# Sums over states on 32-column tiles, context of four heads at a time, and new orders of work, in a kernel with a selective scan, attention and experts

### What does this kernel compute?

```python
dA = jnp.exp(d_t[..., None] * As)                        # scan: 4 paths x 96 channels x 16 states
h = h * dA + (d_t * u_t)[..., None] * B_t[:, :, None, :]
y = jnp.einsum('bkcn,bkn->bkc', h, C_t)                  # the sum over states
...
attn = jax.nn.softmax(scores, axis=-1)                   # 12 heads of 16 channels, 256 tokens
out = jnp.einsum('bhqk,bkhd->bqhd', attn, v)             # the context
...
x = x + gelu(x @ mlp_w1 + mlp_b1) @ mlp_w2 + mlp_b2
moe_out = moe_out + comb[..., e:e + 1] * (gelu(xm @ exp_w1[e] + exp_b1[e]) @ exp_w2[e] + exp_b2[e])
```

### What does the change do?

The channels of a group are renumbered, so that group g holds 8 of the 32 channels of column tile g % 3. Its sum is a matmul with 32 output columns into that tile, in place of one with 96. The context waits for two pairs of heads and computes four heads at four column tiles at once, so it comes three times an attention and not six; a third `probs` buffer holds the pair that comes between. In the blocks after OPENING the buffers of delta and delta_x serve as two more state buffers. All tables of all blocks are new; those of the sums and fillers of TensorE in FIRST and STEADY are shown.

```diff
-        sel = sb("sel", [128, INNER + GROUPS - 1])
+        sel = sb("sel", [128, 32 + DEEP - 1])
...
-        probs = [sb(f"probs{i}", [128, 2, 2, TOKENS]) for i in range(2)]
+        probs = [sb(f"probs{i}", [128, 2, 2, TOKENS]) for i in range(3)]
...
             if opening:
-                states += [buf[:, :, :, :].rearrange("p j t q -> p (j t) q") for buf in probs]
+                states += [buf[:, :, :, :].rearrange("p j t q -> p (j t) q") for buf in probs[0:2]]
+            else:
+                states += [delta_all[:, :, :], delta_x_all[:, :, :]]
...
-                        first = GROUPS - 1 - g
+                        first, row = DEEP - 1 - g // SIDE_BY, 32 * (g % SIDE_BY)
                         for paths in (slice(0, 2 * TOKENS), slice(2 * TOKENS, 4 * TOKENS)):
-                            mm = nc.tensor.matmul(py[0:INNER, :], sel[:, first:first + INNER],
+                            mm = nc.tensor.matmul(py[row:row + 32, :], sel[:, first:first + 32],
                                                   flat(states[g % held])[:, paths],
-                                                  start=False, stop=(g == GROUPS - 1), skip_group_check=True)
+                                                  start=False, stop=(g >= GROUPS - SIDE_BY),
+                                                  tile_position=(0, row), skip_group_check=True)
...
-                        def context(u):
-                            pe.wait_ge(p_done[l], u + 1)
-                            if u in (2, 4):
-                                pe.wait_ge(ctx_scaled[l], u // 2)
-                            for j in range(2):
-                                head = 2 * u + j
+                        def context(ht):
+                            pe.wait_ge(p_done[l], 2 * ht + 2)
+                            if ht:
+                                pe.wait_ge(ctx_scaled[l], ht)
+                            for head in range(QUAD * ht, QUAD * (ht + 1)):
...
-                            if u >= 1:
-                                context(u - 1)
+                            if u in (2, 4):
+                                context(u // 2 - 1)
...
 FIRST "PE":
-        (1, "projected"): [("y_sum", 0), ("y_sum", 1)],
-        (1, 0): [("keep_busy", 2), ("y_sum", 2)],
-        (1, 1): [("keep_busy", 10), ("keep_busy", 1), ("y_sum", 3)],
-        (1, 2): [("keep_busy", 4), ("keep_busy", 6), ("y_sum", 4)],
-        (1, 4): [("y_sum", 5)],
-        (1, 5): [("y_sum", 6), ("y_sum", 7), ("y_sum", 8), ("keep_busy", 3), ("keep_busy", 3)],
-        (1, 6): [("y_sum", 9), ("keep_busy", 1)],
+        (0, 11): [("keep_busy", 5)],
+        (0, "spread"): [("keep_busy", 19)],
+        (0, "output"): [("keep_busy", 30)],
+        (1, "projected"): [("keep_busy", 12), ("y_sum", 0), ("keep_busy", 15)],
+        (1, 1): [("y_sum", 1), ("y_sum", 2)],
+        (1, 2): [("y_sum", 3), ("y_sum", 4), ("keep_busy", 13)],
+        (1, 4): [("y_sum", 5), ("y_sum", 6)],
+        (1, 7): [("y_sum", 7), ("y_sum", 8), ("y_sum", 9)],
+        (1, 10): [("keep_busy", 1), ("y_sum", 11), ("keep_busy", 10)],
...
 STEADY "PE":
-        (1, "turned"): [("ffn_up", 3, 0), ("ffn_down", 1, 1), ("keep_busy", 5), ("y_sum", 0)],
-        (1, "projected"): [("ffn_down", 2, 0), ("keep_busy", 1), ("y_sum", 1)],
-        (1, 4): [("y_sum", 5), ("y_sum", 6)],
-        (1, 6): [("y_sum", 8), ("y_sum", 9), ("keep_busy", 1)],
+        (1, "projected"): [("y_sum", 0), ("y_sum", 1), ("ffn_up", 3, 0)],
+        (1, 4): [("ffn_down", 2, 1), ("y_sum", 4), ("ffn_up", 3, 1), ("y_sum", 5)],
+        (1, 6): [("keep_busy", 6), ("ffn_up", 3, 2), ("y_sum", 6), ("y_sum", 7)],
+        (1, 8): [("keep_busy", 11), ("ffn_up", 4, 1), ("y_sum", 9), ("ffn_up", 4, 2)],
+        (1, 10): [("y_sum", 10), ("y_sum", 11), ("y_norm",)],
```

More of the change, by code:

```diff
@@ L27 @@
 GROUPS = INNER // PACK
+SIDE_BY = INNER // 32
+DEEP = GROUPS // SIDE_BY
 GN_GROUP = WIDTH // 32
@@ L55 @@
     "PE": {
[L56 to L70, removed]
+        (0, "turned"): [("x_turn",), ("group_sums",)],
+        (0, "projected"): [("in_proj",)],
@@ new lines @@
+        (0, 1): [("keep_busy", 7)],
+        (0, 3): [("x_dbl", 0), ("x_dbl", 1), ("dt", 0), ("dt", 1), ("keep_beside", 9), ("spread_delta", 0)],
+        (0, 4): [("keep_beside", 1), ("spread_delta_x",), ("spread_delta", 1)],
+        (0, 5): [("spread_delta", 2), ("spread_delta", 3)],
+        (0, 6): [("y_sum", 0), ("spread_delta", 4)],
+        (0, 8): [("y_sum", 1), ("spread_delta", 5), ("y_sum", 2)],
+        (0, 9): [("spread_delta", 6)],
+        (0, 10): [("y_sum", 3)],
+        (0, 11): [("spread_delta", 7), ("y_sum", 4), ("spread_delta", 8), ("y_sum", 5)],
@@ L71 @@
+        (1, 0): [("spread_delta", 9)],
+        (1, 2): [("y_sum", 6), ("spread_delta", 10), ("y_sum", 7)],
+        (1, 4): [("spread_delta", 11)],
+        (1, 5): [("y_sum", 8)],
+        (1, 6): [("y_sum", 9)],
+        (1, 10): [("y_sum", 10), ("keep_beside", 4)],
+        (1, 11): [("y_sum", 11)],
+        (1, "context"): [("keep_beside", 2), ("y_norm",)],
+        (1, "output"): [("y_turn",), ("y_out",)],
     },
     "DVE": {
-        (0, "turned"): [("x_turn",), ("group_sums",), ("in_proj",), ("silu",), ("x_dbl", 0), ("x_dbl", 1), ("dt", 0)],
@@ L74 @@
[L74 to L79, removed]
+        (0, 1): [("x_turn",)],
+        (0, 2): [("group_sums",)],
+        (0, 3): [("in_proj",)],
@@ new lines @@
+        (0, 5): [("silu",), ("x_dbl", 0), ("x_dbl", 1)],
+        (0, 7): [("dt", 0), ("dt", 1), ("softplus", 0), ("softplus", 1)],
+        (0, 11): [("softplus_log",)],
+        (0, "context"): [("scan", 0)],
+        (1, "projected"): [("scan", 1)],
+        (1, 0): [("scan", 2), ("scan", 3)],
+        (1, 3): [("scan", 4)],
+        (1, 5): [("scan", 5), ("scan", 6)],
+        (1, 7): [("scan", 7), ("scan", 8), ("scan", 9)],
+        (1, 10): [("scan", 10), ("scan", 11), ("y_copy",), ("y_norm",)],
@@ L80 @@
+        (1, "spread"): [("y_turn",), ("y_out",)],
     },
     "ACT": {
[L82 to L86, removed]
+        (0, 0): [("in_proj",), ("x_dbl", 0)],
@@ L87 @@
+        (0, 3): [("x_dbl", 1)],
+        (0, 8): [("softplus", 0), ("softplus", 1), ("softplus_log",)],
+        (0, 10): [("decays", 0), ("decays", 1)],
+        (0, "context"): [("decays", 2), ("decays", 3)],
+        (1, 0): [("decays", 4)],
+        (1, 6): [("decays", 5)],
+        (1, 8): [("decays", 6), ("decays", 7), ("decays", 8)],
+        (1, 9): [("decays", 9)],
+        (1, "context"): [("decays", 10)],
+        (1, "output"): [("decays", 11)],
     },
     "POOL": {
-        (0, "projected"): [("group_sums",), ("silu",)],
@@ L90 @@
[L90 to L94, removed]
+        (0, 0): [("group_sums",), ("silu",)],
+        (0, 2): [("times_C", 0), ("times_C", 1)],
+        (0, 3): [("times_C", 2)],
+        (0, 7): [("times_C", 3), ("times_C", 4)],
@@ L95 @@
+        (0, 10): [("times_C", 5)],
+        (0, "spread"): [("times_C", 6)],
+        (1, 3): [("times_C", 7)],
+        (1, 4): [("times_C", 8), ("times_C", 9)],
+        (1, 7): [("times_C", 10)],
+        (1, 9): [("times_C", 11), ("y_norm",)],
+        (1, 10): [("y_out",)],
     },
@@ L99 @@
     "PE": {
-        (0, "turned"): [("keep_busy", 10), ("x_turn",), ("keep_busy", 6), ("group_sums",)],
+        (0, "turned"): [("keep_busy", 5), ("x_turn",), ("keep_busy", 6), ("group_sums",)],
         (0, "projected"): [("in_proj",)],
         (0, 4): [("x_dbl", 0)],
[L103 to L109, removed]
-        (1, "projected"): [("y_sum", 0), ("y_sum", 1)],
-        (1, 0): [("keep_busy", 2), ("y_sum", 2)],
-        (1, 1): [("keep_busy", 10), ("keep_busy", 1), ("y_sum", 3)],
-        (1, 2): [("keep_busy", 4), ("keep_busy", 6), ("y_sum", 4)],
-        (1, 3): [("keep_busy", 2)],
-        (1, 4): [("y_sum", 5)],
-        (1, 5): [("y_sum", 6), ("y_sum", 7), ("y_sum", 8), ("keep_busy", 3), ("keep_busy", 3)],
-        (1, 6): [("y_sum", 9), ("keep_busy", 1)],
[L118 to L121, removed]
+        (0, 5): [("x_dbl", 1)],
+        (0, 7): [("dt", 0)],
+        (0, 9): [("dt", 1)],
+        (0, 11): [("keep_busy", 5)],
[4 more added lines that the diff above has]
+        (1, 2): [("y_sum", 3), ("y_sum", 4), ("keep_busy", 13)],
+        (1, 3): [("keep_busy", 5)],
+        (1, 4): [("y_sum", 5), ("y_sum", 6)],
+        (1, 7): [("y_sum", 7), ("y_sum", 8), ("y_sum", 9)],
+        (1, 8): [("y_sum", 10)],
+        (1, 10): [("keep_busy", 1), ("y_sum", 11), ("keep_busy", 10)],
+        (1, 11): [("y_norm",)],
+        (1, "context"): [("y_turn",), ("y_out",)],
     },
@@ L127 @@
         (0, 4): [("x_dbl", 0)],
[L128 to L143, removed]
+        (0, 5): [("x_dbl", 1)],
+        (0, 7): [("dt", 0)],
+        (0, 10): [("dt", 1), ("softplus", 0)],
+        (0, "context"): [("softplus", 1)],
+        (0, "spread"): [("softplus_log",)],
+        (1, "turned"): [("scan", 0)],
+        (1, "projected"): [("scan", 1), ("scan", 2)],
+        (1, 0): [("scan", 3), ("scan", 4)],
```

(262 more changed lines are left out.)

117 lines of the change are left out of this document (27 added, 90 removed).

### What does the profiler show before the change?

The page is one execution under the profiler, slowest core; times in us unless marked ns, Lnnn a source line. Parts: engine busy times, 40 slices in busy tenths (PEclk is TensorE's granted clock), DMA queues, the critical chain, the costliest instruction groups (busy, mean ns, idle before and its releaser), DMA issues. The chain is left out here.

```text
span 786.6 us, 9131 instructions
## 1 busy us (share of the span) xinstructions
PE 658.3 (84%) x3358; PEld 413.9 (53%) x3358; DVE 520.4 (66%) x986; ACT 312.8 (40%) x580; POOL 193.2 (25%) x158
## 2 busy tenths in 40 slices
PE   5989667957867779968699789968799799898897
PEld 2234235434323565646256565745356567776597
DVE  2879637669997476677998466767998446543211
ACT  2344112334431233745553133745643325473141
POOL 3559630313542100022433100023432100000000
PEclk9799966768999897989989979989989999999999
DMA  6376920376770000484860000485760000000000
GB/s 123 39 172 156 300 69 0 39 173 163 183 179 1 10 1 1 64 217 108 182 166 1 20 0 0 69 211 118 183 153 4 7 1 1 1 1 11 0 1 11
DMA packets 26642, 61.70 MB, mean 78 GB/s; under 512 B 4928, under 2 KB 12752, under 8 KB 26608
## 3 DMA queue, kind: packets, MB, share of 16 engines
q1 hardware_dynamic: 26608, 61.26, 34.3%
HBM read 53.52 MB, written 3.54 MB: 73 GB/s over the span
## 5 line engine op out<-in xcount | busy, mean ns | idle before, releaser
L1964 POOL TENSOR_TENSOR state<-state,C_rows 128x1024 f32<-128x1024 f32 x42 | 108.8, 2591 | 151.2 <-DVE state L1464 99.3
L1006 PE MATMUL py<-state,sel 128*96 128x512 f32 x168 | 93.7, 689 | 28.0 <-POOL state L1964 27.9
L1079 PE MATMUL pd<-w_dn,act 128*128 128x192 f32 x480 | 88.1, 337 | 4.0 <-ACT act L1844 3.0
L1079 PEld LDWEIGHTS pd<-w_dn,act 128*128 128x128 f32 x480 | 81.2, 197 | 9.7 <-ACT act L1844 5.0
L1063 PE MATMUL pu<-fT,w_up 128*128 128x256 f32 x180 | 62.8, 433 | 4.3 <-ACT act L1844 4.3
L916 PE MATMUL py<-identb 128*32 128x512 bf16 x220 | 66.3, 433 | 0.0
L1006 PEld LDWEIGHTS py<-state,sel 128*96 128x96 f32 x168 | 27.6, 180 | 71.8 <-POOL state L1964 39.6
L1939 POOL TENSOR_TENSOR norm_rstd<-norm_var,half 128x2 f32<-128x2 f32 x20 | 14.0, 698 | 208.9 <-DVE norm_var L1277 208.9
L1464 DVE TENSOR_TENSOR_SCAN state<-decay,dx_rows 128x512 f32<-128x512 f32 x48 | 64.3, 1380 | 0.8
L1844 ACT ACTIVATE act<-pu,b_up 128x256 f32<-128x256 f32 x90 | 37.8, 472 | 61.4 <-PE pu L1067 60.9
L1814 ACT ACTIVATE decay<-d_rows,a_neg 128x255 f32<-128x255 f32 x96 | 41.0, 501 | 32.9 <-DMA d_rows<-delta_dram 32.8
(11 more groups left out here) (295 smaller groups left out, 1252.8 us busy)
## 6 DMA issues: line engine op xcount, KB each, us to landing
dx_rows<-delta_x_dram SPq DMA_DIRECT2D x41, 512.0 KB, 5.3
d_rows<-delta_dram SPq DMA_DIRECT2D x36, 512.0 KB, 6.6
d_rows<-delta_x_dram SPq DMA_DIRECT2D x6, 512.0 KB, 5.3
w_dn<-exp_w_dram SPq DMA_DIRECT2D x1, 2304.0 KB
B_rows<-xdbl SPq DMA_DIRECT2D x4, 512.0 KB, 7.0
C_rows<-xdbl SPq DMA_DIRECT2D x4, 512.0 KB, 10.7
delta_x_dram<-delta_x SPq DMA_DIRECT2D x4, 384.0 KB, 3.4
w_up<-exp_w_dram SPq DMA_DIRECT2D x1, 1536.0 KB
```

Source lines behind the costliest of these rows:

```text
L1006: mm = nc.tensor.matmul(py[0:INNER, :], sel[:, first:first + INNER], flat(states[g % held])[:, paths], start=False, stop=(g == GROUPS - 1) ...
L1079: mm = nc.tensor.matmul(pd[:, WIDTH * tl:WIDTH * (tl + 1)], act[e % 2][:, m, 128 * tl:128 * (tl + 1)], w_dn[:, e, m, :], start=(m == 0), s ...
L1964: nc.gpsimd.tensor_tensor(now, now, C_rows[:, :], ALU.mult).then_inc(sc_done, 1)
```

### How fast was the old version?

| | before |
|---|---|
| time, median of 3 runs (lowest to highest) | 781.6 us (778.33 to 784.48) |
| the profiled execution: its own time, its span | 788.4 us, 786.6 us |
| TensorE busy (matmuls) | 658.3 us, 84% |
| VectorE busy | 520.4 us, 66% |
| ScalarE busy | 312.8 us, 40% |
| GpSimd busy | 193.2 us, 25% |
| mean granted TensorE clock | 0.894 of full speed |
| sums over states (L1006), busy | 93.7 us |
| context (L1227), busy | 49.6 us |
| fillers (L916), busy | 66.3 us |

### Did it help?

The edit saved 5.2% of the run time.

| | before | after |
|---|---|---|
| time, median of 4 runs (lowest to highest) | 782.34 us (778.33 to 784.48) | 740.69 us (739.32 to 742.85) |
| the profiled execution: its own time, its span | 788.4 us, 786.6 us | 742.85 us, 741.1 us |
| TensorE busy, not busy in the span | 658.3 us, 128.3 us | 608.1 us, 133.0 us |
| mean granted TensorE clock | 0.894 | 0.899 |

The ratio of the times is 0.9476, 95% interval 0.943 to 0.9522: 5.2% faster, 41.65 us by the medians. The spans of the two profiled executions differ by more, 45.5 us, because the profiled execution of before was a slow one, 6.1 us above the median.

A forecast was written before the change was run, and what follows sets the result against it. The prediction took TensorE, rarely free, to bound the kernel. Some 18 us from the context and 21 us from overlapping sums made a bound of 39 us; half kept, 19 us, gave 762 us, range 737 to 787 us.

The forecast's parts named there:

- The row of 0.42 us: Context of two heads on TensorE: one 256-column record lasts 0.42 us, 8 records 1.06 us, so two column tiles already run side by side.
- I keep half, 19 us: Where sums run, VectorE's 64 of 80 us does not shrink; part of TensorE's 39 us gain becomes waiting for scans.
- the new orders as a mere frame: Orders in FIRST and STEADY: 11 directly following sums counted, some 21 us; new fillers, 247 for 235, move little.
- The rival of bunched sums: Sums bunched in a slot wait for the last scan and product: 4.9 us in eight bunches, 801 us; slower chance 0.16.

### Why was the prediction wrong?

**The main cause of the gain.** The kernel became 5.2% faster because side-by-side column tiles took TensorE work away, and because the new orders let the sums overlap and kept TensorE's time off work near that of before (133.0 and 128.3 us; it is 145.3 us with the new work in the old orders). With the old sums and the old context put back under the new orders the ratio to the kernel before was 0.9964; TensorE's busy time was then 649.7 us and is 608.1 us in the change, 41.6 us less, for some 38 us of time. With the orders of before and the new sums and context, the ratio was 0.9857: the orders alone are worth 0.4% (not told from zero), the narrower sums and wider context alone 1.4%, and all together 5.2%.

**Right: what limits the kernel, and the size of the work saved.** The prediction read TensorE as the engine that sets the time, and bounded the saving at 39 us: 18 us for the context, four heads in about the time of two, and 21 us for sums that overlap when they follow one another. With the old sums alone put back their busy time was 98.3 us against 76.5 us, so they save 21.8 us. The context takes 28.7 us, 20.9 us less than in the kernel before and 26.7 us less than with the old context alone put back, more than forecast, as four heads take hardly longer than two (0.88 and 0.85 us in the masked attention, 1.09 and 1.06 us in the other). The row of 0.42 us that the prediction read as one record holds two, side by side, which supports the same conclusion. The Trainium skill's "TensorEngine Tiling (Array Packing)", section "Key Properties", says that different tiles can run in parallel; here the trace agrees, with records of two groups starting 0.02 us apart.

**Wrong: "I keep half, 19 us".** This step set the forecast of 762 us, and the measured gain was 41.65 us, more than twice as large: the saved work was 41.6 us by the runs, little above the bound of 39 us, and not half but nearly all of it reached the end. Its reason was that VectorE's work does not shrink where the sums run, so that TensorE would wait for the scans with what it saved. With the new orders the waits for the scans' products are 5.0 us (30.1 before) and the time off work 133.0 us (128.3). VectorE's work was indeed as large as before, but it was not yet the limit: in the second attentions of STEADY it had 81 us of work in 97 us, and now has 80 us in 91 us. Even with the old orders, where more than half was lost (of 36.3 us less busy time some 11 us reached the end), the reason was another: time off work rose from 128.3 to 145.3 us, but the waits for products only from 30.1 to 33.1 us. The rest was mostly TensorE waiting for the attention's shifted queries and row maxima, 13.5 us more.

**Wrong: the new orders as a mere frame.** The prediction counted which sums are neighbours and which fillers are new, and gave the orders no gain. With STEADY's old order alone put back the ratio to the kernel before was 0.9822 against 0.9476, and the sums took 97.6 us of TensorE, nearly all of what they take on 96 columns. Two pairs of sums are neighbours in that old list too, but in the trace the second of a pair waited for its product (3.34 us in one), and none overlapped; in the change three pairs a round do. Most of the difference, 20.2 of 23.2 us, shows in the first attentions, where no sum runs: the new order moved a piece of an expert's work from there into the second attention, and TensorE's time off work in the three first attentions of FIRST and STEADY together is 21.0 us, against 41.0 us with all old orders and 34.1 us before.

**Not settled:** which of the moves in the new orders shortens the first attentions. VectorE's softplus is not the one: moved back alone behind the last context, it left them at 69.7 and 67.8 us (67.5 and 69.5 us in the change), and the ratio of 0.9608 came in part from the second attentions, 2.2 and 3.7 us longer, where scans then waited 6.2 us for delta_x's rows. The four state buffers and the third probs buffer were not tried apart from the rest of the change. In the run with the old orders they were there, and the waits for products stayed, so alone they don't shorten these waits.

**The rival of bunched sums** (eight more waits of 4.9 us, 801 us) did not come: the longest wait for a product is 1.8 us in the change.

### What carries over to other kernels?

A discount for work that "turns into waiting" belongs to an order of work, not to the saving: when a change brings both, read from the trace what the engine waits for, and ask whether the new order still has that wait. The column tiles of the sums saved time only between neighbours in the instruction order whose operands were ready together, so the narrowing and the order that makes neighbours are one change; to judge either, run each without the other. Where all of a span's gain is the busiest engine's busy time, check that its time off work stayed the same, as here (128.3 and 133.0 us), and look what it consists of: one wait went and others came. And time two orders between points that both have in the same place: from the projection to the next turn the change seemed to gain 4.8 us, from the end of the last context it gained 0.6 to 0.8 us.

### What did the runs show of the hardware?

Three neighbours overlap as well as two. The timeline of FIRST after the change, with sums of three groups, in a stretch with a granted clock of 0.52, nearly all of it at the lower level of 1.2 GHz:

```profile
226.09 1.06 PE L1032 MATMUL py<-delta_x,sel 128*32 128x512 f32 x1
226.10 1.07 PE L1032 MATMUL py<-state,sel 128*32 128x512 f32 x2
226.94 1.06 PE L1032 MATMUL py<-delta_x,sel 128*32 128x512 f32 x1
226.96 1.07 PE L1032 MATMUL py<-state,sel 128*32 128x512 f32 x2
...
229.59 0.50 PE L1200 MATMUL ps<-k_stack,q_stack 48*128 48x256 f32 x4
```

Three records run side by side (`x2` joins two groups whose buffers have one name), 12 in all, and the next work starts 3.50 us after the first. Before, one sum of 4 records at the same granted clock of 0.52 took 3.61 us. So three groups took the time of one. The Trainium skill's "TensorE: Matmul & The Clock Gate", section "Measured speedup vs the span model", gives 2.38x for three column tiles; the trace shows about three times, and the measurement decides.

Nor does the order of issue have to alternate between tiles: a group's two matmuls, 4 records on one tile, are issued ahead of the next group's, and the two groups still start together (at 373.67 and 373.68 us in the change).
